# Gates and convolution in one stage: two 1x1 convolutions in sequence on shifted images, in column strips of TensorE, with the gates applied as the branches leave PSUM

**Profile.** One profiled execution on the slowest core, in us unless ns is written; L12 is line 12 of the kernel. 1 busy time (PEld: TensorE's weight loads), 2 busy tenths in 40 slices (PEclk: granted clock), 3 DMA queues, 4 the chain that ended last, 5 costly groups with the idle time before them and its releaser, 6 DMA issues. The chain is left out here.

```text
span 1303.3 us, 32899 instructions
## 1 busy us (share of the span) xinstructions
PE 1037.3 (80%) x9995; PEld 874.9 (67%) x9995; DVE 831.0 (64%) x2814; ACT 672.4 (52%) x1479; POOL 594.1 (46%) x990
## 2 busy tenths in 40 slices
PE   4619778899897875776999999468999984299992
PEld 3519645777676763545999999446667663299991
DVE  6863499555777736774555555557566665488875
ACT  3522268776565434533666666225565543166651
POOL 4700144123434524773444444222246567578770
PEclk9759989999999976997999999769899996599995
DMA  2112000000000007412111111224000001122216
GB/s 76 54 32 44 7 9 16 18 14 20 5 10 2 2 3 292 174 51 76 53 47 46 49 46 37 67 72 163 1 10 24 20 24 34 61 77 71 67 51 200
DMA packets 69590, 69.24 MB, mean 53 GB/s; under 512 B 17665, under 2 KB 62209, under 8 KB 68065
## 3 DMA queue, kind: packets, MB, share of 16 engines
q1 hardware_dynamic: 59264, 45.77, 11.5%
q0 software_dynamic: 10208, 21.99, 5.1%
HBM read 43.11 MB, written 24.60 MB: 52 GB/s over the span
## 5 line engine op out<-in xcount | busy, mean ns | idle before, releaser
L1539 POOL DMA_INDIRECT ys_scratch<-m_rows,m_goal x79 | 88.9, 1125 | 118.3 <-DVE m_rows L1647 112.5
L1598 ACT ACTIVATE m_w_up<-m_up 128x512 f32 x150 | 94.5, 630 | 54.7 <-PE c_ps_s L1575 37.8
L1379 POOL TENSOR_TENSOR a_z<-a_y,a_peak 128x16 f32<-128x16 f32 (+31 forms) x64 | 67.6, 1057 | 109.4 <-DVE a_peak L1290 81.8
L2542 DVE TENSOR_REDUCE c_peak<-c_ps_s 128x2 f32<-128x256 f32 (+1 forms) x128 | 65.3, 553 | 74.4 <-PE c_ps_s L2834 73.5
L2376 POOL TENSOR_SCALAR_AFFINE_SELECT c_e<-c_e 128x256 f32<-128x256 f32 x128 | 49.2, 408 | 115.4 <-ACT c_e L2457 115.3
L1601 ACT ACTIVATE m_w_down<-m_down 128x512 f32 x150 | 93.2, 621 | 15.7 <-PE c_ps_q L1585 8.5
L2457 ACT ACTIVATE c_e<-c_ps_e 128x768 f32<-128x768 f32 x64 | 51.9, 811 | 73.9 <-PE c_ps_e L2859 73.9
L1607 ACT ACTIVATE m_rows<-m_ps_u 128x512 f32<-128x512 f32 x79 | 47.2, 597 | 79.2 <-PE m_ps_l L1575 43.8
L1283 DVE SCALAR_TENSOR_TENSOR a_y<-a_y,a_ps_row 128x1 f32<-128x1 f32 (+51 forms) x256 | 72.4, 283 | 24.3 <-PE a_ps_row L1127 17.9
L1575 PE MATMUL m_ps_u<-m_ext,m_w_up 128*128 128x128 f32 x632 | 84.4, 277 | 0.0
L1539 POOL DMA_INDIRECT ys_scratch<-m_yout,m_goal x71 | 69.3, 977 | 28.9 <-issue 18.4
(11 more groups left out here) (471 smaller groups left out, 3063.3 us busy)
## 6 DMA issues: line engine op xcount, KB each, us to landing
m_rows<-xs_scratch SPq DMA_DIRECT2D x79, 64.5 KB, 1.8
m_xin<-xs_scratch SPq DMA_DIRECT2D x71, 64.5 KB
m_up<-in_m_gate SPq DMA_DIRECT2D x2, 2048.0 KB
m_up<-in_m_up SPq DMA_DIRECT2D x2, 2048.0 KB
m_down<-in_m_down SPq DMA_DIRECT2D x2, 2048.0 KB
m_y<-ys_scratch SPq DMA_DIRECT2D x16, 256.0 KB, 4.6
c_rows<-ys_scratch SPq DMA_DIRECT2D x10, 256.0 KB, 3.4
xc<-in_x SPq DMA_DIRECT2D x4, 512.0 KB, 7.5
```

Source lines behind the costliest of these rows:

```text
L1379: pool.tensor_tensor(z[:, g % ZR, :, 0:wide], y[:, at:at + GROUP, 1:wide + 1], peak[:, g % 2, :, None].to_broadcast([P, GROUP, wide]), ALU ...
L1539: pool.indirect_dma_start(ys_dram, bass.IndirectOffsetOnAxis(goal[:, u:u + 1].bitcast(U32), 0), yout[:, u, :], None).then_inc(stored[u], 16)
L1598: act.activation(w_up[0][:, u % 2, :], m.up[0][:, e, :], ACT.Copy).then_inc(placed[0], 1)
L2542: dve.tensor_reduce(peak[:, b % 2, tile, half, pair[0]:pair[1] + 1, HD], ps_s[:, :, 0:P] if tile == 0 else ps_s[:, :, P:SPAN], AX.X, ALU.m ...
```

**Timings so far.**

| | before |
|---|---|
| median of 3 runs (lowest to highest) | 1306.09 us (1303.43 to 1307.14) |
| the profiled execution, its own time | 1304.98 us |
| its span in the profile | 1303.3 us |
| mean granted TensorE clock | 0.905 |
| 74.3 to 96.0 us (gates): TensorE busy, VectorE busy, clock | 3.56 us, 14.92 us, 0.50 |
| 96.0 to 103.0 us (first images): TensorE busy, VectorE busy, clock | 6.15 us, 2.62 us, 0.64 |
| 103.0 to 155.0 us (convolution): TensorE busy, VectorE busy, clock | 51.84 us, 21.14 us, 1.00 |

**Task.**

```python
def _gn(v, G=32, eps=1e-05):      # group norm over 4 channels and all pixels
    ...
def _L1_conv_ref(x, w1, b1, wa, ba, wb, bb, w2, b2):
    ...
    xp = jnp.transpose(x, (0, 2, 3, 1))
    y = jnp.einsum('bwhc,oc->bwho', xp, w1) + b1      # 3 x 128 channels out
    x1 = spatial_shift1(y[..., :c])        # quarters of the channels move down, up, right, left
    x2 = spatial_shift2(y[..., c:2 * c])   # right, left, down, up; the border pixel is repeated
    x3 = y[..., 2 * c:]
    a = jnp.sum(x1 + x2 + x3, axis=(1, 2))
    hat = jax.nn.gelu(a @ wa.T + ba, approximate=False) @ wb.T + bb
    bar = jax.nn.softmax(hat.reshape(-1, 3, c), axis=1)
    g = bar[:, :, None, None, :]
    out = g[:, 0] * x1 + g[:, 1] * x2 + g[:, 2] * x3
    z = jnp.einsum('bwhc,oc->bwho', out, w2) + b2
    return jnp.transpose(z, (0, 3, 1, 2))

x = x + _L0_conv_ref(_gn(x), L0_conv_memory)
x = x + _L1_conv_ref(_gn(x), L1_conv_w1, ..., L1_conv_b2)
t = _to_tokens(x)
...
```

**Patch.** The two blocks become one. The weights are loaded during the memory lookup. The sums that the gates need are worked out from the unnormalised images beside the second group norm. ScalarE alone writes the padded images, in four groups of four, two before the gates and two after; GpSimd copies their borders. For each image TensorE makes the two shifted branches by eight matmuls, each with 32 of the output channels (a column strip) and its own shifted view of the image, and the third by one full matmul; ScalarE and VectorE apply the three gates while the branches leave PSUM and add them, and a matmul with the second weight follows. Three images are in flight, and the loops are written out. The first weight laid out by shift, the gated copies of the second weight and their products are gone.

```diff
-def norm_vector(dve, g, keep, eps=1e-5):
+def norm_vector(dve, g, keep, beside_sums=None, beside_root=None, eps=1e-5):
...
+    if beside_sums is not None:
+        beside_sums()
     dve.wait_ge(g.summed, 1)
...
+    if beside_root is not None:
+        beside_root()
     dve.wait_ge(g.rstd, 1)
...
+        @block.sync
+        def _(sp):
+            for dst, src in zip((keep.w1t, keep.wat, keep.wbt, keep.w2t, keep.b1s, keep.bas, keep.bbs, keep.b2s), weights):
+                sp.dma_start(dst[:], src).then_inc(keep.w_in, 16)
...
+            def edge_sums():
+                image = keep.xc[:].rearrange("p b (h w) -> p b h w", w=WW)
+                for n, src in enumerate((image[:, :, 0, :], image[:, :, HH - 1, :], image[:, :, :, 0], image[:, :, :, WW - 1])):
+                    dve.tensor_reduce(edge[:, n // 2, n % 2, :], src, AX.X, ALU.add).then_inc(edged, 1)
+                dve.wait_ge(edged, 4)
+                dve.tensor_tensor(diff[:], edge[:, :, 0, :], edge[:, :, 1, :], ALU.subtract).then_inc(edged, 1)
+            def shifted_sums():
+                dve.tensor_tensor(centre[:], g.mv[:, :, 0], g.group[:, 0, :], ALU.subtract).then_inc(edged, 1)
+                dve.wait_ge(edged, 6)
+                middle = centre[:, None, :].to_broadcast([P, 2, B])
+                dve.scalar_tensor_tensor(keep.raw[:, 0:4:2, :], middle, float(T), diff[:], ALU.mult, ALU.add).then_inc(edged, 1)
+                dve.scalar_tensor_tensor(keep.raw[:, 1:4:2, :], middle, float(T), diff[:], ALU.mult, ALU.subtract).then_inc(edged, 1)
+                dve.tensor_scalar(keep.raw[:, STAY, :], centre[:], float(T), None, ALU.mult).then_inc(edged, 1)
             dve.wait_ge(bn_done, B)
             k = SecondNorm(keep)
-            norm_vector(dve, g, k)
+            norm_vector(dve, g, k, edge_sums, shifted_sums)
...
-def gates(nc, top, w1_rows, w1_t, b1, wa_t, ba, wb_t, bb, w2_t, b2, keep):
...
-def shifted_convolution(nc, top, xs_drams, keep):
...
+def gated_convolution(nc, top, xs_drams, keep):
...
+        mix = s.sb("cv_mix", [P, FLOW, T])
+        xnew = s.sb("cv_xnew", [P, 2, 2, P])
+        ps_c = [s.ps(f"cv_ps_c{i}", [P, 2, 512]) for i in range(FLOW)]
+        ps_g = s.ps("cv_ps_g", [P, 512])
+        ps_t = [s.ps("cv_ps_t", [P, 512]), ps_g]
+        ps_pool, ps_hid, ps_hat, ps_bias = ps_g[:, 0:B], ps_g[:, B:2 * B], ps_g[:, 2 * B:5 * B], ps_g[:, 5 * B:6 * B]
...
+        def branch(b, k):
+            return ps_c[b % FLOW][:, k // 2, k % 2 * T:(k % 2 + 1) * T]
...
+        @block.gpsimd
+        def _(pool):
+            for i in range(4):
+                own = slice(4 * i, 4 * i + 4)
+                pool.wait_ge(padded, 4 * (i + 1))
+                for dst, src in ((pad[:, own, 0, 1:17], pad[:, own, 1, 1:17]), (pad[:, own, 17, 1:17], pad[:, own, 16, 1:17]),
+                                 (pad[:, own, 1:17, 0], pad[:, own, 1:17, 1]), (pad[:, own, 1:17, 17], pad[:, own, 1:17, 16])):
+                    pool.tensor_copy(dst, src).then_inc(edged, 1)
+        @block.scalar
+        def _(act):
+            def fill(i):
+                for b in range(4 * i, 4 * i + 4):
+                    act.activation(pad[:, b, 1:17, 1:17], keep.xc[:, b, :].rearrange("p (h w) -> p h w", w=WW),
+                                   ACT.Identity, bias=keep.shift2[:, b:b + 1], scale=keep.rstd2[:, b:b + 1]).then_inc(padded, 1)
+            def scale(b):
+                act.wait_ge(shifted, b + 1)
+                if b == 0:
+                    act.wait_ge(gated, 1)
+                if b >= FLOW:
+                    act.wait_ge(projected, b - FLOW + 1)
+                act.activation(mix[:, b % FLOW, :], branch(b, 0), ACT.Copy, scale=gate[:, 0, b:b + 1]).then_inc(scaled, 1)
+            def store(b):
+                act.wait_ge(turned, b + 1)
+                act.activation(keep.t[:, 2 * b:2 * b + 2, :], ps_t[b % 2][:, 0:T].rearrange("p (a b) -> p a b", b=C),
+                               ACT.Copy).then_inc(stored, 1)
+            act.activation(warm[:, 0:1], keep.shift2[:, 0:1], ACT.Gelu)
+            fill(0)
+            fill(1)
+            act.wait_ge(hid_ps, 1)
+            act.activation(hidden[:], ps_hid, ACT.Gelu, bias=keep.bas[:, 0:1]).then_inc(hid_sb, 1)
+            act.activation(warm[:, 1:2], keep.shift2[:, 0:1], ACT.Exp)
+            act.wait_ge(soft, 3)
+            act.activation(gate[:], hat[:], ACT.Exp).then_inc(exped, 1)
+            fill(2)
+            fill(3)
+            staggered(act, B, [(1, scale), (4, store)])
...
+            def join(b):
+                out = mix[:, b % FLOW, :]
+                dve.wait_ge(scaled, b + 1)
+                dve.scalar_tensor_tensor(out, branch(b, 1), gate[:, 1, b:b + 1], out, ALU.mult, ALU.add).then_inc(joining, 1)
+                dve.wait_ge(joining, b + 1)
+                dve.scalar_tensor_tensor(out, branch(b, 2), gate[:, 2, b:b + 1], out, ALU.mult, ALU.add).then_inc(joined, 1)
+            def add(b):
+                if b == 0:
+                    dve.wait_ge(bias_ps, 1)
+                    dve.tensor_scalar(zbias[:], ps_bias, keep.b2s[:, 0:1], None, ALU.add).then_inc(based, 1)
+                    dve.wait_ge(based, 1)
+                dve.wait_ge(projected, b + 1)
+                if b >= 2:
                     dve.wait_ge(turned, b - 1)
+                dve.scalar_tensor_tensor(xnew[:, b % 2].rearrange("p a b -> p (a b)"), branch(b, 3), zbias[:, b:b + 1],
+                                         keep.xc[:, b, :], ALU.add, ALU.add).then_inc(added, 1)
...
+            dve.tensor_tensor(sums[:], keep.raw[:], keep.rstd2[:, None, :].to_broadcast([P, 5, B]), ALU.mult).then_inc(summed, 1)
+            dve.wait_ge(keep.w_in, 16 * 8)
+            dve.tensor_reduce(bsum[:, 0:1], keep.b1s[:], AX.X, ALU.add).then_inc(base_ready, 1)
+            dve.wait_ge(base_ready, 1)
+            dve.tensor_scalar(bsum[:, 1:2], bsum[:, 0:1], float(T), None, ALU.mult).then_inc(base_ready, 1)
+            dve.wait_ge(base_ready, 2)
+            dve.wait_ge(pool_ps, 1)
+            dve.tensor_scalar(pooled[:], ps_pool, bsum[:, 1:2], None, ALU.add).then_inc(pool_sb, 1)
+            dve.wait_ge(hat_ps, 1)
+            dve.tensor_tensor(hat[:], ps_hat.rearrange("p (k b) -> p k b", b=B), keep.bbs[:, :, None].to_broadcast([P, 3, B]),
+                              ALU.add).then_inc(soft, 1)
+            dve.wait_ge(soft, 1)
+            dve.tensor_reduce(peak[:], hat[:].rearrange("p k b -> p b k"), AX.X, ALU.max).then_inc(soft, 1)
+            dve.wait_ge(soft, 2)
+            dve.tensor_tensor(hat[:], hat[:], peak[:, None, :].to_broadcast([P, 3, B]), ALU.subtract).then_inc(soft, 1)
+            dve.wait_ge(exped, 1)
+            dve.tensor_reduce(total[:], gate[:].rearrange("p k b -> p b k"), AX.X, ALU.add).then_inc(soft, 1)
+            dve.wait_ge(soft, 4)
+            dve.reciprocal(peak[:], total[:]).then_inc(soft, 1)
+            dve.wait_ge(soft, 5)
+            dve.tensor_tensor(gate[:], gate[:], peak[:, None, :].to_broadcast([P, 3, B]), ALU.mult).then_inc(gated, 1)
+            dve.wait_ge(gated, 1)
+            dve.tensor_tensor(part[:], gate[:], keep.b1s[:, :, None].to_broadcast([P, 3, B]), ALU.mult).then_inc(soft, 1)
+            dve.wait_ge(soft, 6)
+            dve.tensor_reduce(mixed[:], part[:].rearrange("p k b -> p b k"), AX.X, ALU.add).then_inc(mixing, 1)
+            staggered(dve, B, [(1, join), (2, add), (5, count)])
...
+            def shift(b):
+                pe.wait_ge(edged, 4 * (b // 4 + 1))
+                if b >= FLOW:
+                    pe.wait_ge(added, b - FLOW + 1)
+                for k in range(2):
+                    for q in range(4):
+                        di, dj = SHIFTS[BRANCH_SHIFT[k][q]]
+                        pe.matmul(branch(b, k)[Q * q:Q * q + Q, :], keep.w1t[:, k * C + Q * q:k * C + Q * q + Q],
+                                  pad[:, b, di:di + HH, dj:dj + WW], start=True, stop=True)
+                di, dj = SHIFTS[STAY]
+                pe.matmul(branch(b, 2), keep.w1t[:, 2 * C:3 * C], pad[:, b, di:di + HH, dj:dj + WW],
+                          start=True, stop=True).then_inc(shifted, 1)
+                if b == 1:
+                    pe.wait_ge(mixing, 1)
+                    pe.matmul(ps_bias, keep.w2t[:], mixed[:], start=True, stop=True).then_inc(bias_ps, 1)
+            def project(b):
+                pe.wait_ge(joined, b + 1)
+                pe.matmul(branch(b, 3), keep.w2t[:], mix[:, b % FLOW, :], start=True, stop=True).then_inc(projected, 1)
+            def turn(b):
                 pe.wait_ge(added, b + 1)
-                if not early:
+                if b >= 2:
                     pe.wait_ge(stored, b - 1)
                 for h in range(2):
-                    last = pe.transpose(ps_t[u][:, h * P:(h + 1) * P], xnew[:, u, h, :], keep.ident[:])
+                    last = pe.transpose(ps_t[b % 2][:, h * P:(h + 1) * P], xnew[:, b % 2, h, :], keep.ident[:])
                 last.then_inc(turned, 1)
 
```

(169 more changed lines are left out.)

**After the run.** Change in run time: -2.3%.

| | before | after |
|---|---|---|
| median of 10 runs | 1307.14 us | 1277.15 us |
| ratio, 95% interval | | 0.9769, 0.9746 to 0.9792 |
| first convolution record on TensorE | 96.85 us | 83.11 us |
| first branch product copied or scaled out of PSUM | 99.38 us | 88.03 us |
| from one image to the next | 3.50 us | 2.28 us |

The change is faster by 2.3% (2.1 to 2.5%), 30 us. The next block starts 30.8 us earlier, and that is the whole of it. The profiled execution of the changed kernel was disturbed behind the convolution (span 1301.3 us), so what lies behind it is read from a second trace of the same kernel, in the first experiment.

What follows compares the result with a forecast made beforehand. TensorE was taken to bound the convolution: images from 83.4 us, plus 40, 3 and 2 us, end at 128.5 against 156.6 us; that 28 us gain, less one or two for code fetching, gave 1279 us, range 1268 to 1293 us.

Steps and rivals of the forecast that it cites:

- TensorE sets the pace before and after: Convolution: bound by TensorE at 3.50 us per image before; after, TensorE's 2.5 us exceeds DVE's 1.9 to 2.1 us.
- 2.5 us per image: New convolution, TensorE's work per image: 16 x 0.083 for strip records + 4 x 0.23 for full records + 0.25.
- The price of the strips: New convolution: strip records pass at 21.3/256 = 0.083 us each, since strips overlap; 16 of them per image.
- the 40 us: New convolution: TensorE's time for all images, 16 x 2.5 = 40 us.
- 3.50 us as 2.33 and 1.27 us: Old convolution, per image: 2.33 us for five shifted matmuls and 1.27 us for five joins of weights.
- The sum: Merged stage: begins at 76.3, images from 83.4, plus 40, 3 and 2 us: ends at 128.5 us against 156.6.
- The way to the first image: Merged stage's front: table and eight paddings to 81.6, TensorE on images at 83.4 us; about 1.5 us more beside the norm.
- 3 us for a low clock and 2 us of drain: New convolution: 3 us added for a clock low at first, and 2 us for drain at the end.
- One or two microseconds for code fetched beside the slot filling: Code fetched beside the slot filling: one or two us taken off the gain of 28 us.
- The whole stage on the path: End of the convolution: nearly all of the 28 us gain counts, since the next stage waits for the whole block.
- The strongest way to the other side: Strips run one after another, 3.7 us instead of 1.3: 4.9 us per image, kernel 1316 us; slower by over 0.3%: 0.04.

Runs made afterwards that it cites:

- the first experiment: The changed kernel, unaltered, profiled again for a trace of an undisturbed execution: one run, 1273.6 us, span 1271.9 us.

**Why the prediction held, and where its steps were off.**

The main cause of the gain is that TensorE computes the shifted branches on four strips of 32 columns at once, which shortens an image from 3.50 to 2.28 us; the shorter way to the first image is the smaller part. Shown: with the new convolution alone, behind the old gates, the kernel took 1287.8 us and the next block began 20.1 us earlier; with the new front alone it took 1299.3 us and the next block began 8.8 us earlier; both together give 30.8 us there and a median of 1277.15 us against 1307.14 us. With all eight strip matmuls of an image on the same 32 columns the kernel took 1308.0 us: the gain was gone.

- **TensorE sets the pace before and after.** Forecast, and true. Before, it was busy 51.84 of 52 us of the convolution; after, its work follows without a gap, and with one of VectorE's operations per image left out (0.48 us) the pace stayed at 2.28 us.
- **2.5 us per image.** The direction was right, the size too large: 2.28 us. The 16 strip records had been priced at 0.083 us each from the strips of a later stage, 1.33 us per image; they took 1.01 us, 0.063 each. The two full matmuls had been priced at 0.92 us and took 1.06 us; the transposes 0.25 and 0.22 us. The price of the strips is the step that missed most: 16 x 0.32 = 5 us of the 40 us. It was a busy time divided by a number of records; below the list stands why that came out too high.
- **What strips are worth.** The Trainium skill, in TensorEngine Tiling (Array Packing), under Theoretical Speedup and Key Properties, says that tiles of 32 columns work independently and give up to 4 times the throughput. The traces agree: in steps of 0.22 us four records start on four strips and one on one strip. The 16 records together took 3.57 us on one strip and 1.01 us on four, 3.5 times.
- **3.50 us as 2.33 and 1.27 us.** The forecast read the five shifted matmuls and the five joins of an image before the change from their busy times. With their tails these come to more than the image, even without its transposes. From start to start it is 2.17 us for the five shifted matmuls, 1.11 us for the joins and 0.22 us for the transposes. The sum did not use the split.
- **The way to the first image.** TensorE was to start on images at 83.4 us and did at 83.11 us. The norm was to take 1.5 us more and took 1.15 us more; another 0.39 us had already passed ahead of it, so that it ended 1.54 us later. The sum left out the other eight paddings: they stand on ScalarE from 84.10 to 88.13 us, between the gates (ready at 84.96 us) and their first use at 88.03 us. TensorE meanwhile made the branches of two images and then waited. From the first image to the third it was 7.10 us, against 5.33 us where the same convolution ran behind the old gates, with ScalarE free: the wait cost about 1.8 us.
- **3 us for a low clock and 2 us of drain.** From 83.11 us to the last statistics at 125.75 us are 42.6 us, 36.5 of them 16 x 2.28, so 6.1 us went to start and drain instead of 5. The two terms come near the total, but not for their reasons, and that is luck. The first three images took 2.3 us over the pace: about 1.8 of them are the wait for the first gate, which leaves 0.5 us for the low clock instead of 3. The first 16 strip records took 1.94 us instead of 1.07: the granted clock was 0.50 of full speed, 1.2 GHz, from 72 to 84 us, where TensorE was busy 4.4 of 12 us. In the second trace of the same kernel the strips of the second image took 1.94 us as well, instead of 1.31, and the third image started no later for it. The drain, from the last image's strips at 119.68 us to the last statistics, exceeded an image's 2.28 us by 3.8 us, not 2.
- **One or two microseconds for code fetched beside the slot filling.** No run shows this term. The images follow each other at 2.28 us, and behind the convolution 1145.7 us passed against 1146.5 us.
- **The whole stage on the path.** True: 30.8 us earlier at its end, 30.0 us in the medians. The forecast of 28 us at that place and 1279 us was too small a gain by the pace (16 x 0.22 = 3.5 us), of which start and drain took 1 us back.
- **The strongest way to the other side**, strips one after another, was priced at 3.7 us per image for the strips, 4.9 us in all, and 1316 us. Forced on 13 of the 16 images, it measured 3.57 us, 4.85 us and 1308.0 us. The price was right; the condition doesn't hold when the strips differ.

The price of the strips, 0.083 us a record, can be followed in the trace of the kernel before. In the stage that it came from, eight such records show as one piece:

```profile
934.48 0.64 PE L2873 MATMUL c_ps_o<-c_e,c_vx 128*32 128x256 f32 x8
```

Each record lasts 0.38 to 0.40 us in the profile, and four of them start together, some 0.22 us after the four before. So the piece ends with a tail, beside which the next records already run: those started 0.46 us behind the first of the eight, which makes 0.057 us a record. In a group of eight the tail weighs twice what it does in one of 16. The strips passed there as fast as in the new convolution.

What stays open: what a kernel gains whose ScalarE doesn't write the last eight paddings ahead of the first gate. The 1.8 us are an estimate of it from two traces; it was not tried.

**What to carry to other kernels.**

When an output can be cut in groups of 32 channels that each need their own view of the input, matmuls on different 32-column strips cost about a quarter of what they cost one after another. Here eight of them and two full matmuls (2.1 us per image) replaced five joins of weights and five full matmuls (3.3 us). A busy time of a short group of matmuls divided by its records is too high a price, since the tail of the group is in it (0.083 against 0.063 us a record): take the time from start to start. In a merged stage, look at what the engine that applies the first result still has in its queue: here eight paddings kept the gates from their first use for 3 us, and the kernel for about 1.8 us.

**What the runs showed of the hardware.**

- Four strips at once: 16 records of 256 columns in float32 took 1.01 us on four strips and 3.57 us on one, at full clock. On four strips the next four records start 0.22 us after the last four; on one strip the next single record does.
- The order among strips hardly matters at this depth: strip by strip in runs of four records 1.02 us, strip after strip in runs of two 1.01 us. The Trainium skill, in TensorE: Matmul & The Clock Gate, Part 3: Packing small matmuls — row/col tiling, says that matmuls start and end strictly in program order. If that held back every record behind one that waits for its own strip, this order would have taken up to 13 x 0.21 = 2.8 us. The measured pace decides for this case: it doesn't. The profile doesn't say on which strip a record ran, and the ends of records are modelled, so the order of single records can't be read from it.
- A full float32 matmul of 256 columns took 0.43 us in a row of five. Beside strips it took 0.53 us until the next began. The same projection took 0.53 us with strips behind it and 0.44 us with transposes behind it, so some 0.1 us stands at the change from full matmuls to strips. The Trainium skill, in TensorEngine Tiling (Array Packing), Key Properties, says that a change of tiling mode drains the engine. The 0.1 us agrees with it in direction and in place, but no run here takes it apart.
